# A scan layer's output phases in another order: other buffers for X, ternary weights made earlier, late products in other slots

**Profile.** The page is one execution under the profiler, slowest core; times in us unless marked ns, Lnnn a source line. Parts: engine busy times, 40 slices in busy tenths (PEclk is TensorE's granted clock), DMA queues, the critical chain, the costliest instruction groups (busy, mean ns, idle before and its releaser), DMA issues.

```text
span 3381.4 us, 32670 instructions
## 1 busy us (share of the span) xinstructions
PE 3001.3 (89%) x9564; PEld 1764.1 (52%) x9564; DVE 2485.6 (74%) x2615; ACT 1624.2 (48%) x2939; POOL 1918.8 (57%) x978
## 2 busy tenths in 40 slices
PE   2699999899799999988999999889999888888788
PEld 1344444587455555864555557645555433333376
DVE  2546544344799997459999965599999499999835
ACT  1331422244577775235666642367777354544322
POOL 6133230000699995008999940199999289898700
PEclk9899999999899999998999999989999999899898
DMA  8423411397022223531222234212222334344252
GB/s 223 75 63 69 89 42 44 134 330 270 22 102 104 104 104 112 201 143 49 100 104 104 104 125 173 103 60 102 104 105 104 110 111 143 110 151 152 76 180 91
DMA packets 139946, 396.31 MB, mean 117 GB/s; under 512 B 15750, under 2 KB 31680, under 8 KB 127424
## 3 DMA queue, kind: packets, MB, share of 16 engines
q1 hardware_dynamic: 130624, 361.45, 30.4%
q0 software_dynamic: 9216, 33.56, 5.0%
HBM read 306.87 MB, written 88.08 MB: 117 GB/s over the span
## 4 chain that ended last, share of the span: by engine, by line
PE 23%; DVE 17%; POOL 9%; issue 8%; ACT 2%; DMA 1%; POOLq 0%; DVEq 0%; SPq 0%; ACTq 0%
DVE l_ps L1994 12%; PE l_ps L1486 12%; POOL l_dBu L1261 6%; DVE l_g L2008 4%; PE l_ps L1456 3%; PE l_ps L1410 3%; PE l_ps L1304 3%; PE l_ps L1367 1%; PE l_ps L1318 1%; POOL l_g L1245 1%; DMA l_w_out_rows<-in_w_out 1%; ACT l_ps L1740 1%; POOL l_s L1253 1%; POOL l_s L1279 0%; ACT L1747 0%
## 5 line engine op out<-in xcount | busy, mean ns | idle before, releaser
L1994 DVE TENSOR_TENSOR_SCAN l_ps<-l_ps,l_dBu 128x512 f32<-128x512 f32 x1024 | 1197.2, 1214 | 20.2 <-ACT l_ps L1740 12.3
L1261 POOL TENSOR_TENSOR l_dBu<-l_s,l_rep 128x2048 f32<-128x2048 f32 x256 | 1168.3, 4564 | 12.8 <-DVE l_ps L1994 12.3
L1456 PE MATMUL l_ps<-l_g,l_ident 128*128 128x512 f32 x1536 | 779.8, 633 | 179.3 <-DVE l_g L2008 178.4
L1740 ACT ACTIVATE l_ps<-l_s,l_cols 128x512 f32<-128x512 f32 x1024 | 684.7, 684 | 395.4 <-DVE l_g L2008 365.0
L2008 DVE TENSOR_TENSOR l_g<-l_ps,l_rep 128x1024 f32<-128x1024 f32 x512 | 626.6, 1224 | 36.6 <-DVE l_ps L1994 0.5
L1318 PE MATMUL l_ps<-l_Th,l_w_in_parts 128*128 128x512 f32 x1536 | 591.9, 442 | 0.1
L1456 PEld LDWEIGHTS l_ps<-l_g,l_ident 128*128 128x128 f32 x1536 | 296.5, 199 | 517.9 <-issue 282.9
L1253 POOL TENSOR_TENSOR l_s<-l_s,shared 128x512 f32<-128x512 f32 x64 | 81.6, 1275 | 647.2 <-DVE l_rep L1969 414.2
L1318 PEld LDWEIGHTS l_ps<-l_Th,l_w_in_parts 128*128 128x128 f32 x1536 | 288.6, 188 | 133.5 <-issue 78.7
L1245 POOL TENSOR_TENSOR l_g<-l_g 128x512 f32<-128x512 f32 x256 | 326.4, 1275 | 36.0 <-DVE l_g L2008 26.8
L1318 PE MATMUL l_ps<-l_Tl,l_w_in_parts 128*128 128x512 f32 x768 | 300.3, 391 | 0.0
(11 more groups left out here) (245 smaller groups left out, 4155.3 us busy)
## 6 DMA issues: line engine op xcount, KB each, us to landing
l_w_in_parts<-w_in_split SPq DMA_DIRECT2D x96, 1024.0 KB, 5.0
l_ring<-in_w_out SPq DMA_DIRECT2D x128, 256.0 KB, 3.1
l_w_out_rows<-in_w_out SPq DMA_DIRECT2D x48, 512.0 KB, 3.7
l_ring<-in_w_in SPq DMA_DIRECT2D x32, 512.0 KB, 5.4
w_in_split<-l_wh SPq DMA_DIRECT2D x32, 512.0 KB, 5.7
w_in_split<-l_wl SPq DMA_DIRECT2D x32, 512.0 KB, 6.8
gates<-l_sg_new SPq DMA_DIRECT2D x64, 256.0 KB, 2.0
l_sg_old<-gates SPq DMA_DIRECT2D x64, 256.0 KB, 2.7
```

Of the source, the lines that this page charges most:

```text
L1261: nc.gpsimd.tensor_tensor(dBu[:, q % 2, :, :], du[:, par, :].unsqueeze(1).to_broadcast([P, 4, BANK]), rep[:, 4 * q:4 * q + 4, :], ALU.mult)\
L1456: ins = nc.tensor.matmul(ps[:, YB, :], ident[:], g[:, p % 4, n, :], start=(at_ == 0 and n == 0), stop=False)
L1740: nc.scalar.activation(ps[:, HB + n % 4, :], delta[:, par, :], ACT.Exp, scale=column(j, A_0 + n))\
L1994: nc.vector.tensor_tensor_scan(ps[:, HB + n % 4, :], ps[:, HB + n % 4, :], dBu[:, (n // 4) % 2, n % 4, :], 0.0, ALU.mult, ALU.add)\
```

**Old kernel.**

| what | value |
|---|---|
| median time, 3 runs | 3387.78 us |
| profiled execution: its time, its span | 3383.23 us, 3381.4 us |
| PE (TensorE) busy | 3001.3 us, 89% |
| DVE (VectorE) busy | 2485.6 us, 74% |
| POOL (GpSimd) busy | 1918.8 us, 57% |
| ACT (ScalarE) busy | 1624.2 us, 48% |
| mean granted TensorE clock | 0.957 of full |
| scans, DVE L1994 | 1024 of 1214 ns each |
| products with C, DVE L2008 | 512 of 1224 ns each |

**Computes.**

```python
def _L1_attn_ref(hidden_states, ...):            # width 2048 inside, 16 states
    ...
    state = dA * state + (d_t * u_t)[..., None] * B_t[:, None, :]
    y_t = jnp.einsum('bdn,bn->bd', state, C_t)
    ...
    y = jnp.swapaxes(ys, 0, 1) + u * D_param
    y = y * jax.nn.silu(gate)
    return y @ W_out.T

def _L1_ffn_ref(x, ternary, scales):
    s = scales.reshape(OUT_F, IN_F // GROUP, 1)
    w = ternary.astype(jnp.float32).reshape(OUT_F, IN_F // GROUP, GROUP) * s
    return jnp.einsum('bsi,oi->bso', x, w.reshape(OUT_F, IN_F))

h = h + _L1_attn_ref(_layernorm(h, axis=-1), ...)
h = h + _L1_ffn_ref(_layernorm(h, axis=-1), L1_ffn_ternary, L1_ffn_scales)
```

**Patch.**

- In the output phases of units 0 and 1 the normalised blocks go to two slots of the weight ring and two buffers that hold the next unit's rows, not to all four ring slots. So the first two ternary weights are made during rows 11 and 12 of the output products, and their high and low parts stand earlier in the queues of ACT and VectorE. The loads for them are issued at row 8.
- In the last output phase the residual, the norm statistics and the normalisation go block by block, and rows 0 and 1 of y and of the output weights are loaded during tile 14 of the scan into buffers of their own.
- The late steps, and the copies and norm operations that belong to them, stand in other slots. The stores of y in the last scan are issued later by one tile.
- Counters are reckoned from the number of blocks of a phase (with MOVED = 0 all phases keep four).

```diff
-OUT_AT = {2: (0,), 3: (1, 2), 4: (3,), 5: (4, 5), 6: (6,), 7: (7, 8), 9: (9, 10), 10: (11,), 11: (12, 13),
-          12: (14,), 13: (15,)}
-FFN_AT = {26: (16,), 27: (17, 18), 28: (19,), 29: (20, 21), 30: (22,), 31: (23,)}
-TURN_AT = 23
+MOVED = 0
+LATE_FROM = (0, 32, 64, 96)
+O_STEPS = (0, 2, 1, 2, 1, 2, 0, 0, 1, 2, 1, 2, 1, 1)
+TAKE_AT, STATS_AT, STD_AT, NORM_AT, TURN_AT, TURNED_AT = 17, 18, 21, 21, 22, 24
+FFN_FROM, F_STEPS, DONE_AT = 25, (1, 2, 1, 2, 2), 33
...
+        y2 = at("y_first_rows", 16 * KB, [P, 2, BANK], base=xT_at)
+        w2 = at("w_first_rows", 20 * KB, [P, 2, HID], base=xT_at)
...
+        Xn = [ring[:, 2, :], ring[:, 3, :], Hu[0], Hu[1]]
...
 # SyncE, last scan
+                        if at_ == 0 and j == DT - 2:
+                            for n in range(2):
+                                sp.wait_ge(s_ys[n], 16 * (LAST * (DT // 2) + 1))
+                                sp.dma_start(y2[:, n, :], y_dram[LAST * DT + n, :, :]).then_inc(s_fin[n], 16)
+                                sp.dma_start(w2[:, n, :], a["w_out"][n, :, :]).then_inc(s_fin[n], 16)
+                        if at_ == 1 and j >= 2:
+                            keep_y(j - 2)
+                            gate_load(LAST, j, j % 2)
...
 # SyncE, output phase
+                    if j == 8:
+                        tern_loads(0)
+                        tern_loads(1)
...
 # ScalarE, last scan: before, n == 5 of a tile for the copies, n == 13 for the deviation
+                    if n % 2 == 0:
+                        return
+                    for name, b in late_events(j * 8 + n // 2, "take", "std", "turned", "done"):
...
 # ScalarE, output phase
-                    nc.scalar.activation(yh[:, j % 2, :], yr[:, j % 2, :], ACT.Copy)
-                    nc.scalar.activation(wh[:, j % 2, :], wr[:, j % 4, :], ACT.Copy).then_inc(s_hi, 1)
+                    nc.scalar.activation(yh[:, j % 2, :], y_row(K, j), ACT.Copy)
+                    nc.scalar.activation(wh[:, j % 2, :], w_row(K, j), ACT.Copy).then_inc(s_hi, 1)
...
                     for t in range(2):
                         transposed(t, Th, x0 + 2 * t, N_PAIR[t])
+                    high_ffn(0)
+                    high_ffn(1)
                     squares(K + 1)
...
 # VectorE, output phase
+                    if j in (11, 12):
+                        ternary(j - 11)
...
                 if more:
+                    for n in range(len(order)):
+                        residual(n)
+                    for n in range(len(order)):
+                        residual_norm(n)
+                    for n in range(len(order)):
+                        if n >= 2:
+                            dve.wait_ge(s_xt, x0 + 2 * (n - 2) + 2)
+                        normalised(n)
                     for t in range(2):
                         low_tile(t, x0 + 2 * t, N_PAIR[t], Tl, Th, s_Tl)
+                    low_ffn(0)
                     weigh_dt_b_c(K + 1)
...
+                    for n in range(len(order)):
+                        low_x(n, x0 + 8)
+                    low_ffn(1)
+                else:
+                    residual(0)
+                    residual_norm(0)
+                    for n in range(1, 4):
+                        residual(n)
+                        residual_norm(n)
+                        normalised(n - 1)
+                    low_x(0, x0)
+                    normalised(3)
+                    low_x(1, x0)
+                    low_ffn(0)
+                    low_x(2, x0)
+                    low_x(3, x0)
+                    low_ffn(1)
```

More of the change, by code:

```diff
@@ L761, with late_plan, put, blocks @@
 STEPS = DT + KT
-OUT_AT = {2: (0,), 3: (1, 2), 4: (3,), 5: (4, 5), 6: (6,), 7: (7, 8), 9: (9, 10), 10: (11,), 11: (12, 13),
-          12: (14,), 13: (15,)}
-FFN_AT = {26: (16,), 27: (17, 18), 28: (19,), 29: (20, 21), 30: (22,), 31: (23,)}
-TURN_AT = 23
+MOVED = 0
[3 more added lines that the diff above has]
+FFN_FROM, F_STEPS, DONE_AT = 25, (1, 2, 1, 2, 2), 33
+LATE_BLOCKS = [(LATE - 1, t) for t in range(4 - MOVED, 4)] + [(LATE, t) for t in range(4)]
+LATES = len(LATE_BLOCKS)
+def late_plan():
+    steps, at = {}, {}
+    def put(slot, name, b):
+        at.setdefault(slot, []).append((name, b))
+    for b, s0 in enumerate(LATE_FROM):
+        n = b * STEPS
+        for s, count in [(s0 + k, c) for k, c in enumerate(O_STEPS)] + \
+                        [(s0 + FFN_FROM + k, c) for k, c in enumerate(F_STEPS)]:
+            steps[s] = steps.get(s, ()) + tuple(range(n, n + count))
+            n += count
+        assert n == (b + 1) * STEPS
+        put(s0 + len(O_STEPS) - 1, "summed", b)
+        put(s0 + TAKE_AT, "take", b)
+        put(s0 + STATS_AT, "stats", b)
+        put(s0 + STD_AT, "std", b)
+        put(s0 + NORM_AT, "norm", b)
+        put(s0 + TURN_AT, "turn", b)
+        put(s0 + TURNED_AT, "turned", b)
+        put(s0 + FFN_FROM + len(F_STEPS) - 1, "ffn", b)
+        put(s0 + DONE_AT, "done", b)
+    return steps, at
+LATE_STEPS, LATE_EVENTS = late_plan()
+def blocks(K):
+    return range(4 - MOVED) if K == LATE - 1 else range(4)
 HALVES = 8
@@ L976, in norms_before, with y_row, w_row @@
         def norms_before(K):
-            return 4 * (min(K + 2, UNITS) + phase(K))
+            return 4 * min(K + 2, UNITS) + tiles_before(phase(K))
+        def y_row(K, j):
+            return y2[:, j, :] if K == LAST and j < 2 else yr[:, j % 2, :]
+        def w_row(K, j):
+            return w2[:, j, :] if K == LAST and j < 2 else wr[:, j % 4, :]
         def phase(K):
@@ L984, in norms_late, with tiles_before, po_before, pf_before @@
         def norms_late(K):
[L986 to L991, removed]
+            return LATES if K == LAST else 0
+        def tiles_before(I):
+            return 4 * I - (MOVED if I >= LATE else 0)
+        def po_before(I):
+            return I * (DT - 1) + tiles_before(I)
+        def pf_before(I):
+            return I * (KT - 1) + tiles_before(I)
+        def late_events(slot, *names):
+            return [(name, b) for name, b in LATE_EVENTS.get(slot, ()) if name in names]
         def tiles(engine, body, first, last):
@@ L1108, in late_h, with keep_y @@
                         sp.wait_ge(s_lts, tb * 16)
-                    sp.dma_start(Htb, rows(h_dram, LATE, tb)).then_inc(s_lth, 16)
+                    sp.dma_start(Htb, rows(h_dram, *LATE_BLOCKS[tb])).then_inc(s_lth, 16)
                 def late_out(tb):
                     sp.wait_ge(s_lt4, tb + 1)
-                    sp.dma_start(rows(out, LATE, tb), Htb).then_inc(s_lts, 16)
+                    sp.dma_start(rows(out, *LATE_BLOCKS[tb]), Htb).then_inc(s_lts, 16)
+                def keep_y(j):
+                    sp.wait_ge(s_y, LAST * DT + j + 1)
+                    sp.dma_start(y_dram[LAST * DT + j, :, :], u[:, j, :]).then_inc(s_ys[j % 2], 16)
                 def last_transfers(j):
-                    m, tb, part = LAST * DT + j, j // 4, j % 4
-                    steps = late_steps(j)
+                    m = LAST * DT + j
                     if j < DT - 2:
@@ L1122, in last_transfers @@
                         sp.dma_start(w_dt[:], a["w_dt"][j + 2, :, :]).then_inc(s_wdt, 16)
[L1123 to L1138, removed]
+                    for at_ in range(8):
+                        slot = j * 8 + at_
+                        for _, b in late_events(slot, "done"):
+                            late_out(b)
+                            if b + 1 < LATES:
+                                late_h(b + 1)
+                        for n in LATE_STEPS.get(slot, ()):
+                            late_w(2 * n + HALVES)
+                            late_w(2 * n + HALVES + 1)
+                        for _, b in late_events(slot, "turn"):
+                            if b + 1 < LATES:
+                                late_y(b + 1)
+                        if at_ == 0 and j == DT - 2:
[6 more added lines that the diff above has]
+                            gate_load(LAST, j, j % 2)
                 if K == LAST:
@@ L1142, in _ @@
                         last_transfers(j)
-                    late_out(3)
+                    late_out(LATES - 1)
+                    keep_y(DT - 2)
                 else:
@@ L1209, in _ @@
                         sp.wait_ge(s_wfs[n], 16 * (KT // 2))
-                for n, t in enumerate(OUT_ORDER):
-                    sp.wait_ge(s_h4, I * 4 + n + 1)
+                for n, t in enumerate([t for t in OUT_ORDER if t in blocks(K)]):
+                    sp.wait_ge(s_h4, tiles_before(I) + n + 1)
                     sp.dma_start(rows(out, K, t), H[:, t, :]).then_inc(s_out, 16)
-            sp.wait_ge(s_out, LAST * 64)
-            sp.wait_ge(s_lts, 64)
+            sp.wait_ge(s_out, 16 * tiles_before(LAST))
+            sp.wait_ge(s_lts, 16 * LATES)
         @block.gpsimd
@@ L1420, in late_work @@
                 def late_work(j, at_):
[L1422 to L1434, removed]
+                    slot = j * 8 + at_
+                    for n in LATE_STEPS.get(slot, ()):
```

(161 more changed lines are left out.)

83 lines of the change are left out of this document (22 added, 61 removed).

**Forecast.** VectorE was taken to pace the last scan, TensorE the output phases except at layer-norm waits. 5 + 6.4 + 1.5 + 7 + 6.6 + 3 = 29.5 us off 3387.8 gave 3358; predicted 3359 us, range 3349 to 3370.

**After the run.** New time over old: 0.9878, so faster.

The changed kernel takes 3346.05 us (median of 4 runs, 3341.33 to 3346.83), against 3385.86 us for the kernel before on the same chip: ratio 0.9878, 95% interval 0.9866 to 0.9890.

The account below looks back on a forecast made before the run.

Parts of the forecast that it names:

- The last scan, forecast 7 us: Scan of unit 3: VectorE waits 12.3 us for ACT's exponentials; moved copies and freed TensorE slots save 7 us of it.
- The end of the last scan, forecast 12.9 us: From VectorE's last product to the first output product: three terms, 5, 6.4 and 1.5 us saved.
- No way through memory, 6.4 us: Behind the last scan: rows 0 and 1 already on chip, so ACT's split follows its copy of y at once, 6.4 us saved.
- TensorE drained in time, 5 us: End of the last scan: late steps finish two slots earlier, so TensorE can drain before the last sums of y, 5 us saved.
- Faster first products after a shorter pause, 1.5 us: Start of the last output phase: a shorter pause may spare TensorE some slow first products, 1.5 us saved, an estimate.
- The norm gaps: Two earlier output phases: ternary weights move under the out products, a low part into the squares wait; 3.3 us each, 6.6 both.
- that of the last phase, forecast 3 us: Last output phase: it loses its two ternary weights and small gaps in the norm chain, 3 us saved.
- The third and fourth normalisation: Earlier output phases: their new wait for transposes should fit in the 4.03 us that VectorE waits for the squares.
- The strongest way to the other side: Last scan: late products, two to a slot, reach ACT's earlier copies too late; 16 stops of 2.7 us add 43 us; slower 0.02.

**Why the prediction was wrong.**

The direction was right, and so were most of the mechanisms. The forecast was 3359 us, the kernel took 3346.05 us, below the range. The main cause of the gain is the last scan together with its end: 22.7 of the 37.7 us between the two profiles. With only the late work put back in its former slots the kernel took 3367.32 us instead of 3346.05 us, and its scan and the pause behind it 17.4 us more. With only the early loads of the first rows taken back, 6.5 us come back in the pause behind the scan. The shorter norm gaps of the three output phases make 9.7 us. What the forecast missed is above all one term: it put nothing for the late normalisation (VectorE's norm of unit 2's blocks, done four times during the last scan), which became 5.2 us shorter in all.

**The last scan, forecast 7 us, measured 14.7 us (484.9 to 470.2 us; 486.0 us with the old slots back; 467.3 and 467.6 us in two profiles of nearly the same scan).** This step failed: the term was mis-sized, because one of its two parts was missing.

- *The waits.* The prediction took part of the 12.3 us for which VectorE waited for exponentials, and blamed ACT's large copies beside the softplus as well as the sums of y. The sums were the cause: before, ACT waited 42.3 us for them at the start of a tile, because late steps stood in the last two slots of the tile before, ahead of its last sums; and while ACT waits, it makes no exponentials. With the steps moved out of these slots ACT waits 6.8 us, and VectorE's waits inside the scan fall from 13.4 to 5.5 us, by 7.9 us. With only the steps put back the scan takes 477.6 us, and VectorE again waits 11.3 us for ACT, while most of the copies stay in their new places. So the size here was nearly right, while of its two reasons the copies are worth 2.6 us at most.
- *The late normalisation (in slot 22 of a block's 32 before, in slot 21 now), which the sum did not have at all.* The same VectorE operation on the same data took 2.17 to 2.69 us before and 1.09 to 1.10 us now, four times: 5.2 us. In slot 22 it starts while GpSimd's multiplication of 4.5 us runs, and it ends 0.55 us behind that one, whenever it began. In slot 21 it starts when the multiplication is done, beside a GpSimd operation of 1.26 us. Moved one slot later in the changed kernel, it took 3.33 to 3.42 us each, and the scan 5.4 us more. The prediction weighed the change of slot only by who waits for the result. What the operation itself costs in its slot stood in the trace before, in its mean of 2.4 us beside 0.8 us for the same shape in the output phase.

The two parts make 13.1 us. Of the last 1.6 us, 0.3 us are gaps too short for the view of waits. The rest is no idle time: instructions that follow one another without a stop overlap by about 0.09 us in the trace, and with fewer stops more of them do.

**The end of the last scan, forecast 12.9 us, measured 8.0 us.** The forecast had three terms.

- *No way through memory, 6.4 us:* right. From the start of ACT's last copy of y to the first output product it took 10.5 us before, and 4.0 us now. With only this taken back it took 10.5 us again.
- *TensorE drained in time, 5 us:* this step failed too, it gave 1.5 us. From the start of VectorE's last product to the end of the last sum of y it took 11.2 us before and 9.7 us now. The late steps stand two slots earlier, but the clock took the gain: at the end of the tile before TensorE had little to do, it was idle for 3.55 us at the tile's start, and then its granted clock was 0.52 (the 1.2 GHz level) for 7 us, just where the steps began. With four spare products in the idle time the clock was 1.00 there, and the last sum ended 6.7 us after the start of VectorE's last product. That is 4.5 us less than before, near the 5 us that were forecast, in this stretch. The whole time did not show it: 3347.05 us. With the normalisation one slot later and no spare products the low stretch of the clock was over earlier, and it took 7.1 us. So the half clock is what cost the gain; that the idle time brought it rests on the one run with spare products.
- *Faster first products after a shorter pause, 1.5 us:* nothing. No row stood behind this term. The first pair of output products took 1.22 us as before; 4.1 us of idle time still stand ahead of it, where it was 10.6 us.

**The norm gaps (last output product to first ternary product) of units 0 and 1, forecast 6.6 us, measured 6.8 us, and that of the last phase, forecast 3 us, measured 2.9 us:** right. VectorE's chain sets this gap, and it lost two ternary weights; in the two earlier phases one low part went into the wait for the squares as well, which fell from 4.03 to 2.90 us. (The parts named for one early gap, two weights of 1.21 us and a low part of 1.1 us, make 3.5 us, not the 3.3 us of the sum; the gap became 3.4 us shorter.) The third and fourth normalisation now wait for transposes; that cost nothing that is seen. No run undid this part alone, so its share rests on the traces; all five runs, which keep it, show the same gaps of 25.6 and 15.6 us.

**What was not in the sum:** output and ternary products became 4.4 us shorter over the three phases, and the rest of the kernel changed by about 1 us. Their instructions are the same, and between profiles of kernels that do not differ there the same stretches vary by 1.8 us (output products) and 2.6 us (ternary products). So this part is not claimed for the change. The forecast also started from 3387.8 us, while the kernel before took 3385.86 us in the comparison.

**The strongest way to the other side,** that two steps to a slot make VectorE wait for ACT's earlier copies, did not come. A milder form did: three times, in tiles 1, 8 and 12, the sums of y are late and VectorE waits for TensorE, 5.0 us in all and 2.8 us at most. With the steps back in their former slots 0.5 us of it was left.

A rule on ports bears on the two durations of the normalisation. The Trainium skill, page "SBUF — State Buffer", section "SBUF: two separate sides", says that VectorE and GpSimd share one pair of ports, which a GpSimd operation or a VectorE operation in a two-port mode holds for its whole instruction while the other is blocked. The trace agrees: VectorE's operation ends 0.55 us behind GpSimd's in all of the cases read, in turn GpSimd's next operation, started before VectorE's had ended, took 1.51 us instead of 1.27 us, and scans, which take one input from PSUM (the memory that TensorE writes its sums to), stay at 1.2 us beside the same multiplication. The runs show the coincidence in time and not the port itself, nor the mode of VectorE's operation.

**What to carry to other kernels.**

When work is moved between slots of a busy loop, cost it twice: by who waits for its result, and by what runs beside it in the new slot; an operation whose duration differs between stages (0.8 us in one, 2.4 us in another) tells of something in its way. Keep late work, which can stand anywhere, out of the slots whose end another engine waits for: here a wait of ACT there became a wait of VectorE. Work packed earlier, behind an idle stretch of TensorE, may start at half clock, so that a gain counted in products at full clock is not all there.

**What the runs showed of the hardware.**

- A VectorE operation that takes 0.7 to 0.8 us alone (128x1024 float32, from on-chip memory to on-chip memory, with mean and deviation as scalars) took 2.2 to 3.4 us when it started within GpSimd's multiplication of 128x2048 elements (4.5 us). It ended 0.55 us behind the latter. Even beside a GpSimd operation of 1.26 us it took 1.1 us, and GpSimd's next one 1.51 us instead of 1.27 us.
- TensorE's granted clock fell to 0.52 behind a stretch in which it was 53% busy (3.70 of 7.00 us) and idle for 3.55 us at a time; in the run with the idle time filled it was 1.00 in that place. Where the half clock falls moved from profile to profile: with the normalisation one slot later and nothing filled, the low stretch was over some 23 us before the end of the scan, in the changed kernel some 14 us before it.
